# A two-layer attention and expert kernel: the setup of its weights rewritten, and filler work moved inside each batch

## The chip, the cores and the metric

The kernel runs on one core of a Trainium2 chip, in one launch. The metric is the device time of that launch in microseconds. The kernel before was timed three times: 1305.48, 1305.7 and 1305.96 us, median 1305.7.

## The reference

The input `x` is 8 batches of 512 tokens by 128 channels. Two layers are applied, each on a layer-normalized copy of the running sum:

```
xn = layernorm(x)
x  = x + attn0(xn) + moe0(xn)      # 16 heads of 64, windows of 64 tokens, 16 stored keys and values per head,
                                   # rmsnorm with gamma ahead; moe0: 8 experts silu(x Wg) * (x Wu) Wd, routing weights
                                   # from a sigmoid "zone", with a top-2 fallback, normalized
xn = layernorm(x)
x  = x + attn1(xn) + moe1(xn)      # 16 heads of 8, rope, causal over 512 tokens; moe1: 8 experts gelu(x W1 + b1) W2 + b2,
                                   # the expert with the largest gate only
```

Both softmaxes subtract a row maximum. The kernel makes it from a rough product of scores ahead of the exact one.

## The kernel before, in words

All five engines have an instruction stream of their own, written out by hand, with semaphores between them. The work is tiled as 4 tiles (`NT`) of 128 tokens by one batch of 512 tokens; `for b in range(BATCH)` runs over the 8 batches, and in each the first layer goes in two halves `a` of 8 heads and 4 experts, and the second layer in 4 groups (`NG`) of 4 heads.

**The banks.** `claims()` (L121 to L228) lists every job that takes a PSUM bank, in TensorE's order, with the semaphore and count at which the bank is free again. `bank_plan()` (L231) gives each job the bank that was claimed longest ago. There are 7, and one is held for `pv1` in part of the second layer, so a job waits for the release of the seventh job back (the sixth, with `pv1` held). `claim` (L605) is the wait in TensorE's stream.

**Setup.** SyncE issues all loads at once (L403 to L416), the weights that need work into parts of the large tile `big`. GpSimd clears small tiles, makes the scales, and then fills QS and KS, 128x6144 of bf16 each, and two rows of KS with -1 (L1017 to L1032). VectorE waits for the first loads, scales the keys by gamma (L1250), normalizes the first batch (`xn` L1097, `hn` L1128), converts constants, and splits each f32 weight into a rounded part and a remainder (`split_weights`, L1259: a cast L1265 and a subtraction L1266). TensorE folds the query and key weights of each head into one matrix (L497 to L502), and the stored keys (L503 to L508), and waits until VectorE has split the result into `aq` (L1280, L1281). From there the first batch's queries, rough scores (`rough0`), maxima (`maxima0`, `turned_maxima0`), turned `x`, routing and values follow (L613 to L627). `routing` on VectorE is a chain of 37 small steps, L1173 to L1231; its result is turned by TensorE (`turn_weights`) and copied to `wT` (L1237).

**A batch, first layer.** TensorE's order of one half is L684 to L745: `pm_scores` (L690, L691), exact scores (L701, L705), experts (`expert0`, three jobs each: weight row `wb`, `gate`, `up`), the sums over probabilities (`den`, L718, L723), `down0`, queries of the other half, `spreads0` (L663), `rough0`, `weighted_values0` (L674, L680), `out0`. VectorE's order is L1335 to L1362: `glu_fn(e)` is three instructions (L1314, L1317, L1321), the last of them writes `glc` for `down0` and frees the expert's `wb` bank; `split_h` splits the next batch's turned `hT` (L1102, L1104, L1133). ScalarE copies and exponentiates, GpSimd masks the probabilities (L1049).

**A batch, second layer.** TensorE runs a loop of 69 slots (L833). Slot n holds rough score job n (0 to 43), exact score job n - 19, and the values of what is masked by then (job n - 22). VectorE's loop (L1417) has a maximum per rough job (L1421) and, at the last slot of a group, three small steps (L1427 to L1429); one slot later TensorE turns these (L852). Other jobs are put at fixed slots by constants: the last two experts (`EXPERT_AT`), the next batch's turned `x` (`TURN_X`) and its routing product (`TURN_Z`), and VectorE's routing steps from slot 51 on (`ROUTE_AT`). After the loop come the next batch's first values and its turned weights (L860, L861).

## Time and profile before

| | |
|---|---|
| median of three runs | 1305.7 us |
| profiled execution, its own time | 1303.87 us |
| its span | 1302.1 us |
| mean granted clock of TensorE in it | 0.979 |
| busy time of TensorE | 1149.8 us (88%) |
| of its weight loads | 808.6 us (62%) |
| of VectorE | 840.6 us (65%) |
| of ScalarE | 548.0 us (42%) |
| of GpSimd | 303.3 us (23%) |

Times in the profile count from the start of the span. PE is TensorE's matmuls, PEld its weight loads, DVE VectorE, ACT ScalarE, POOL GpSimd, SPq SyncE's queue. L12 is line 12 of the kernel. A row of the timeline has the start, the time until its last instruction ended, engine, line, operation, output and inputs, and how many instructions are merged in it; in square brackets stands how long the engine was idle before it and on what it waited.

### The profile page before, as it was taken

The page shows a single profiled execution, that of the slowest core. Times are in us where ns is not written, and L with a number is a line of the kernel's source. Part 1 is how long each engine was busy: PE and PEld are TensorE (multiplying, and loading weights), DVE is VectorE, ACT ScalarE, POOL GpSimd, SP SyncE. Part 2 cuts the span into 40 slices and gives each one's busy share as a digit, 9 for nine tenths or more (in the row PEclk, how much of TensorE's full clock was granted, in tenths as well). Part 3 has the DMA queues.
Part 4 walks back from the last instruction along what each step waited for, and adds up shares of the span by engine and source line. Part 5 has one row for each costly group of instructions (what it writes and reads, how often), then busy time and mean ns, then how long its engine had stood idle before and what let it go on. Part 6 is the DMA issues. An engine that isn't in the chain of part 4 may idle for free.

```text
span 1302.1 us, 26548 instructions
## 1 busy us (share of the span) xinstructions
PE 1149.8 (88%) x10585; PEld 808.6 (62%) x10672; DVE 840.6 (65%) x1895; ACT 548.0 (42%) x985; POOL 303.3 (23%) x615
## 2 busy tenths in 40 slices
PE   2579988999899989999889997999989998899887
PEld 2457764777557774577646774477745776467753
DVE  7764587547865487645875478664876459764563
ACT  0243336433463425633364333733356432653135
POOL 6121114220250203411052101512025110431113
PEclk9889999999999999999999999999999999999899
DMA  6000030002100030000300012000300003000030
GB/s 246 18 1 3 25 71 15 19 2 72 29 27 2 1 87 24 18 2 8 81 23 18 3 49 51 11 19 1 86 16 26 3 1 87 15 18 2 29 70 10
DMA packets 34634, 41.97 MB, mean 32 GB/s; under 512 B 3560, under 2 KB 29296, under 8 KB 34480
## 3 DMA queue, kind: packets, MB, share of 16 engines
q1 hardware_dynamic: 34512, 40.27, 11.6%
q8 instruction: 85, 1.39, 0.4%
q14 instruction: 37, 0.30, 0.1%
HBM read 25.06 MB, written 15.20 MB: 31 GB/s over the span
## 4 chain that ended last, share of the span: by engine, by line
PE 65%; DVE 21%; DMA 5%; ACT 4%; issue 4%; POOL 1%; SPq 0%; DVEq 0%; POOLq 0%; ACTq 0%
PE banks L529 10%; PE banks L513 6%; PE banks L514 6%; PE banks L515 6%; PE banks L828 5%; DVE mx L1421 5%; PE banks L680 4%; PE banks L800 4%; PE banks L705 4%; PE banks L812 3%; PE banks L522 3%; DMA KS<-scratch 3%; PE banks L723 2%; ACT big L976 2%; DMA scratch<-big 2%
## 5 line engine op out<-in xcount | busy, mean ns | idle before, releaser
L1421 DVE TENSOR_REDUCE mx<-banks 128x1 f32<-128x384 f32 (+3 forms) x352 | 205.5, 633 | 52.2 <-PE banks L800 50.6
L976 ACT ACTIVATE big<-banks 128x512 f32<-128x512 f32 (+1 forms) x352 | 177.2, 560 | 131.7 <-PE banks L812 129.4
L1067 POOL TENSOR_SCALAR_AFFINE_SELECT big<-big 128x128 f32<-128x128 f32 (+2 forms) x352 | 122.2, 347 | 454.7 <-ACT big L976 445.0
L871 ACT ACTIVATE big<-banks 128x512 f32<-128x512 f32 x192 | 114.7, 598 | 175.1 <-PE banks L515 160.4
L1049 POOL TENSOR_SCALAR_AFFINE_SELECT big<-big 64x512 f32<-64x512 f32 x128 | 83.7, 654 | 314.0 <-ACT big L923 299.7
L800 PE MATMUL banks<-KS,QS 96*128 96x384 bf16 (+3 forms) x512 | 120.9, 306 | 20.3 <-DMA KS<-scratch 11.3
L812 PE MATMUL banks<-QS,KS 98*128 98x256 bf16 (+3 forms) x512 | 115.5, 305 | 1.9 <-DMA QS<-mrows 1.4
L828 PE MATMUL banks<-big 128*32 128x512 f32 (+3 forms) x1024 | 97.4, 453 | 13.4 <-POOL big L1067 13.0
L1314 DVE SCALAR_TENSOR_TENSOR glu<-act,banks 128x512 f32<-128x512 f32 x64 | 43.9, 686 | 100.1 <-ACT act L905 98.5
L1329 DVE TENSOR_TENSOR oT<-banks,spread 128x512 f32<-128x512 f32 x64 | 44.3, 692 | 93.7 <-PE banks L529 64.2
L957 ACT ACTIVATE act<-banks,small 128x512 f32<-128x512 f32 x64 | 44.0, 688 | 143.4 <-PE banks L515 143.4
L905 ACT ACTIVATE act<-banks 128x512 f32<-128x512 f32 x64 | 38.3, 598 | 155.1 <-PE banks L515 155.1
L923 ACT ACTIVATE big<-banks 64x512 f32<-64x512 f32 x128 | 75.7, 591 | 13.2 <-PE banks L705 10.5
L529 PE MATMUL banks<-wd,glc 128*128 128x128 f32 x512 | 72.3, 284 | 6.4 <-DVE glc L1321 6.4
L797 PE MATMUL banks<-mask,identb 128*128 128x128 bf16 x384 | 75.5, 224 | 0.0
L529 PEld LDWEIGHTS banks<-wd,glc 128*128 128x128 f32 x512 | 63.3, 191 | 18.4 <-DVE glc L1321 12.5
L529 PEld LDWEIGHTS banks<-w,act 128*128 128x128 f32 x512 | 66.5, 192 | 6.7 <-ACT act L957 2.3
L812 PEld LDWEIGHTS banks<-QS,KS 98*128 98x128 bf16 x512 | 45.5, 100 | 38.6 <-issue 12.8
L529 PE MATMUL banks<-w,act 128*128 128x128 f32 x512 | 68.4, 276 | 0.0
L513 PE MATMUL banks<-hTs,aq 128*128 128x512 f32 x128 | 54.0, 422 | 15.2 <-DVE gpm L1285 15.2
L1138 DVE CAST big<-big 128x512 f16<-128x512 f32 x128 | 50.2, 425 | 25.9 <-ACT big L871 25.7
L705 PE MATMUL banks<-big,hT 128*64 128x512 f32 x256 | 65.6, 592 | 0.0
(233 smaller groups left out, 2321.2 us busy)
## 6 DMA issues: line engine op xcount, KB each, us to landing
scratch<-big SPq DMA_DIRECT2D x16, 384.0 KB, 2.6
QS<-scratch SPq DMA_DIRECT2D x32, 192.0 KB, 4.1
KS<-scratch SPq DMA_DIRECT2D x32, 192.0 KB, 4.9
scratch<-big SPq DMA_DIRECT2D x16, 256.0 KB, 2.2
xin<-in_x SPq DMA_DIRECT2D x8, 256.0 KB, 2.8
x<-in_x SPq DMA_DIRECT2D x8, 256.0 KB, 3.0
scratch<-big SPq DMA_DIRECT2D x16, 128.0 KB, 1.8
out<-hn SPq DMA_DIRECT2D x8, 256.0 KB, 2.5
```

The costliest lines, as they stand in the source:

```text
L513: pe.matmul(o, w[0], m[0], start=first, stop=False, skip_group_check=True)
L514: pe.matmul(o, w[1], m[0], start=False, stop=False, skip_group_check=True)
L529: mm = pe.matmul(ysum[:, P * t:P * (t + 1)], tokens[:, P * t:P * (t + 1)], w, start=(first and t == 0), stop=last, skip_group_check=True)
L705: mm = pe.matmul(o[SEG * w:SEG * (w + 1), :].rearrange("p (h q) -> p h q", h=HH), hT[:, k:k + SEG], q32[:, :, k:k + SEG], start=False, sto ...
L800: mm = pe.matmul(o[:, w * j:w * (j + 1)], QS[0:MROW, g % LOADED, h0 + j, P * t:P * (t + 1)], KS[0:MROW, g % LOADED, h0 + j, 0:w], start=Fa ...
L812: mm = pe.matmul(o[:, w * j:w * (j + 1)], KS[0:MROW + 2, g % LOADED, h0 + j, P * i:P * (i + 1)], QS[0:MROW + 2, g % LOADED, h0 + j, P * i: ...
L828: mm = pe.matmul(o[32 * h:32 * h + 32, P * i:S], v1[:, i, GH * g + h, :], ring[:, (NEJ * g + n) % RING, w * (h - h0):w * (h - h0 + 1)], st ...
L871: scalar.activation(dst, src, ACT.Copy).then_inc(sem[done], 1)
L976: scalar.activation(ring[:, m % RING, 0:w * k], bank(b, ("scores1", m))[:, 0:w * k], ACT.Exp)\
L1049: pool.affine_select(out=block_, in_=block_, compare_op=ALU.is_ge, fill=0.0, base=0, pattern=[[0, HH], [1, SEG]], channel_multiplier=-1).t ...
L1067: pool.affine_select(out=block_, in_=block_, compare_op=ALU.is_ge, fill=0.0, base=0, pattern=[[0, k], [1, P]], channel_multiplier=-1).then ...
L1421: dve.reduce_max(mx1[:, 0, t, h0:h0 + k], bank(b, ("rough1", slot))[:, 0:w * k].rearrange("p (h k) -> p h k", h=k), AX)\
```

## The change

Constants and the order of the jobs in a batch:

```diff
-TURN_X, TURN_Z = 44, 46
+TURN_X, TURN_Z = 22, 22
+PM_AT = 62
-EXPERT_AT = {2: 6, 8: 7}
+EXPERT_AT = {5: 6, 11: 7}
# TensorE, inside a half
-                    o = claim(("pm_scores", a))
...
-                    if a == 0 and b:
+                    if a or b == 0:
+                        pm_scores(up, claim, a)
+                    else:
                         turn_out1(up_last, claim_last)
...
                     if a == 0:
                         queries(up, claim, 1, range(HH))
-                    expert0(4 * a + 2)
-                    spreads0(a)
-                    if a == 0:
+                        spreads0(0)
                         rough0(up, claim, 1)
+                        expert0(2)
+                    else:
+                        expert0(6)
+                        spreads0(1)
# TensorE, in the loop of slots
+                    if slot == PM_AT and more:
+                        pm_scores(up_next, claim_next, 0)
+                    if slot == values_slot(NG - 1) and more:
+                        values0(up_next, claim_next, 0, range(1))
...
-                    values0(up_next, claim_next, 0, range(NT))
+                    values0(up_next, claim_next, 0, range(1, NT))
# VectorE, inside a half
-                    glu_fn(4 * a + 2)
                     if a == 0:
                         maxima0(b, 1)
+                    elif more:
+                        split_h(up_next)
+                    glu_fn(4 * a + 2)
...
-                    if a and more:
-                        split_h(up_next)
                     glu_fn(4 * a + 3)
```

`claims()` and ScalarE's order follow: `tanh0(2)` comes behind the copies of the spreads, and the exponential of `pm_scores` (`pm_probs`) in slot 63. `pm_scores` and `pm_probs` are now functions with the same instructions.

The setup. The loads get a semaphore for each group and another order, and those that need work go to other places (KS, `spread`, `glc`), so that `big` holds only what is folded:

```diff
+            load("wkT", place["wkT"], "keys")
+            load("gbc", place["gbc"], "keys")
+            sp.dma_start(xin[:, :, :], x_d[0].rearrange("(t p) d -> p t d", p=P)).then_inc(sem["x_loaded"], 16)
+            load("wqT", place["wqT"], "fold")
+            load("small", small[:, :], "small")
+            load("pmkT", place["pmkT"], "fold")
+            load("mask0", place["mask0"], "masks")
+            load("selpm", place["selpm"], "masks")
+            load("wv", place["wv"], "wv")
+            load("wg", place["wg"], "wg")
...
-            sp.wait_ge(s_clear, CLEARED)
             store_rows0(upto(0), 0)
```

TensorE folds first and takes the queries one by one; ScalarE rounds:

```diff
+            fold_heads(range(HH))
...
+            fold_heads(range(HH, H))
+            pe.wait_ge(loads["small"], 16)
+            turn_x(first, claim_first)
             turn_h(first, claim_first)
...
+            for h in range(HH):
+                pe.wait_ge(s_kept, min(max(2, h + 1), 6))
+                queries(first, claim_first, 0, range(h, h + 1))
+            route_product(first, claim_first)
...
             rough0(first, claim_first, 0)
+            pe.wait_ge(s_split, 1)
+            values0(first, claim_first, 0, range(NT))
...
             turn_maxima0(first, claim_first, 0)
...
# ScalarE
+            kept(0)
+            kept(2)
+            copy(first, xT[:, :], bank(0, "xT"), "xT_made", 1, "xT_copied")
             copy(first, hT[:, :], bank(0, "hT"), "hT_made", 1, "hT_copied")
...
+            kept(1)
+            kept(3)
...
+            queries(0, 0, range(CH))
+            scalar.wait_ge(loads["wv"], 16)
+            rounded(wv[0][:, :], place["wv"], gam)
+            queries(0, 0, range(CH, HH))
+            scalar.wait_ge(loads["wg"], 16)
+            rounded(wg[0][:, :, :], blocks("wg", NE))
...
# GpSimd
-            scales(upto(0), 0, True)
-            pool.memset(QS[:, :, :, :], 0.0).then_inc(s_clear, 1)
-            pool.memset(KS[:, :, :, :], 0.0).then_inc(s_clear, 1)
...
-            pool.memset(KS[MROW:MROW + 2, :, :, :], -1.0).then_inc(s_clear, 1)
...
-            pool.wait_ge(s_set, SETUP_ALL)
+            pool.wait_ge(sem["scales0"], 1)
+            pool.tensor_tensor(sc[:, 1, :], sc[:, 0, :], half[:, :], ALU.pow).then_inc(sem["scales0"], 1)
...
             zero_windows(upto(0), None)
```

VectorE fills the 96 rows of QS at its start, scales the keys, takes the moments and four of the six steps of the scales, and from then on only makes remainders; the last of them and KS are done inside batch 0, ahead of its first `glu_fn`:

```diff
+            dve.memset(QS[0:MROW, :, :, :], 0.0).then_inc(s_rows, 1)
+            dve.wait_ge(loads["keys"], 32)
...
+            moments0(up_first)
...
+            norm0(up_first, None)
+            dve.wait_ge(s_const, 2)
+            kept(0)
+            kept(2)
+            split_h(up_first)
...
+            kept(1)
+            kept(3)
...
             queries16(up_first, 0, range(HH))
+            dve.wait_ge(s_round, 1)
+            scaled(place["wv"], gam, wv[1][:, :], raw(wv[0])).then_inc(s_split, 1)
+            remainder("wg", wg, 2)
+            split_x(up_first)
+            route_zone(0)
             maxima0(0, 0)
             turned_maxima0(0, 0)
...
+            remainder("wu", wu, 3)
...
                 if b:
                     add_output(upto(b - 1))
+                else:
+                    remainder("w1", w1, 4)
...
+                    dve.memset(KS[0:MROW, :, :, :], 0.0).then_inc(s_minus, 1)
+                    dve.memset(KS[MROW:MROW + 2, :, :, :], -1.0).then_inc(s_minus, 1)
+                    dve.wait_ge(loads["layer1"], 16 * 4)
```

`kept(n)` on ScalarE rounds one folded bank into the upper part of `aq` and on VectorE makes its lower part; `rounded` is one ScalarE copy, `remainder` one VectorE subtraction.

## Rows read from the trace of the kernel before

**Rows 1.** Starts of the copy to wT, first and last of eight.

```profile
L1237 DVE COPY wT<-banks x8: 404/408/413, 72.1 to 1145.6; 24x512 bf16<-24x512 bf16 x8
```

**Rows 2.** Windows: stretch, length, busy us by engine, granted clock, DMA share, GB/s.

```profile
core 0: us, PE busy (x) PEld busy (x) DVE busy (x) ACT busy (x) POOL busy (x), PEclk, DMA share, GB/s
10.70:24.30 13.60, 7.01 (x64) 6.93 (x64) 13.60 (x5) 0.00 (x0) 13.48 (x5) 1.00 0.97 373
67.30:74.20 6.90, 2.57 (x8) 1.22 (x11) 4.91 (x28) 0.04 (x1) 0.00 (x0) 0.51 0.01 2
225.00:378.40 153.40, 142.13 (x1316) 100.04 (x1327) 101.39 (x236) 68.60 (x124) 35.72 (x75) 0.99 0.11 28
```

**Rows 3.** Timeline of the setup, 8 to 26 us.

```profile
8.41 5.22 POOL L1025 MEMSET QS<- 128x6144 bf16 x1
9.38 1.23 DVE L1250 TENSOR_TENSOR big<-big 128x1024 f32<-128x1024 f32 x1 [4.46 <-DMA big<-in_selpm]
10.64 13.68 DVE L1097 TENSOR_SCALAR xn<-xin,mv,sc 128x128 f32<-128x128 f32 x4
...
24.57 1.11 PE L522 MATMUL banks<-small,hn 128*128 128x128 f32 x4 [6.80 <-DVE hn L1128]
```

**Rows 4.** Timeline of the setup, 40 to 75 us.

```profile
40.91 0.79 PE L513 MATMUL banks<-hTs,aq 128*128 128x512 f32 x1 [15.23 <-DVE gpm L1285]
...
50.13 0.43 DVE L1138 CAST big<-big 128x512 f16<-128x512 f32 x1 [0.28 <-ACT big L871]
...
55.20 0.42 DVE L1160 COPY gmT<-banks 16x512 bf16<-16x512 bf16 x1 [0.64 <-PE banks L522]
...
63.56 0.19 DVE L1191 TENSOR_TENSOR rt<-rt 128x32 f32<-128x32 f32 x1 [0.48 <-ACT rt L889]
...
71.41 0.58 PE L522 MATMUL banks<-identb,wpx 128*128 128x128 bf16 x4 [6.14 <-DVE wpx L1231]
...
74.06 0.44 PE L701 MATMUL banks<-QS,neg 98*64 98x512 bf16 x2
```

**Rows 5.** Groups by line and shape: busy us, mean ns of one; ScalarE's from the page.

```profile
L871 ACT ACTIVATE big<-banks 128x512 f32<-128x512 f32 x192 | 114.7, 598 | 175.1 <-PE banks L515 160.4
...
L1265 DVE CAST wg<-big 128x1024 fp32r<-128x1024 f32 x1 | 0.7, 695 | 0.0
...
L1104 DVE TENSOR_TENSOR hTs<-hT,hTs 128x512 fp32r<-128x512 f32 x1 | 0.7, 693 | 0.0
...
L1102 DVE CAST hTs<-hT 128x512 fp32r<-128x512 f32 x1 | 0.4, 427 | 0.0
```

**Rows 6.** DMA issues of the setup: KB, us from issue to landing.

```profile
big<-in_pmkT SPq DMA_DIRECT2D x1, 128.0 KB, 4.9
```

**Rows 7.** Timeline of batch 0, 75 to 86 us.

```profile
76.20 6.14 POOL L1049 TENSOR_SCALAR_AFFINE_SELECT big<-big 64x512 f32<-64x512 f32 x8 [11.39 <-ACT big L923]
...
81.03 0.69 DVE L1314 SCALAR_TENSOR_TENSOR glu<-act,banks 128x512 f32<-128x512 f32 x1 [7.33 <-ACT act L905]
...
84.28 1.16 PE L529 MATMUL banks<-wd,glc 128*128 128x128 f32 x8
```

**Rows 8.** TensorE's waits in one batch, 225.0 to 378.4: us in total, times, longest.

```profile
PE banks L522 <- DVE mpx L1429: 3.0, 2, 1.6
...
PE banks L555 <- DVE glc L1321: 1.1, 1, 1.1
...
PE banks L529 <- DVE glc L1321: 0.8, 1, 0.8
```

**Rows 9.** Timeline of the same batch, second half, 281 to 285 us.

```profile
282.29 0.69 DVE L1321 TENSOR_TENSOR glc<-glu,banks 128x512 f32<-128x512 f32 x1
...
283.03 0.31 PEld L674 LDWEIGHTS banks<-ppm,pmv 32*128 32x128 f32 x8 [0.22 <-DVE glc L1321]
```

**Rows 10.** Timeline of the same batch, from slot 46 to the end of the slots.

```profile
361.34 0.95 PE L586 MATMUL banks<-small,xT 128*128 128x8 f32 x8
...
376.95 0.19 DVE L1231 TENSOR_TENSOR wpx<-rt,wpx 128x32 bf16<-128x32 f32 x1
...
377.55 0.40 PE L522 MATMUL banks<-identb,wpx 128*128 128x128 bf16 x4
```

More of the change, by code:

```diff
@@ L611, in claiming, with fold_heads @@
                 return claim
-            first, claim_first = upto(0), claiming(0)
-            turn_h(first, claim_first)
-            pe.wait_ge(s_set, SETUP_FIRST)
-            queries(first, claim_first, 0, range(HH))
+            def fold_heads(heads):
+                for h in heads:
+                    r, c = DH0 * (h % 2), h // 2
+                    rows = slice(r, r + DH0)
+                    mm = pe.matmul(banks[:, fold[2 * (h % 2) + c // 4], P * (c % 4):P * (c % 4) + P], place["wqT"][rows, P * c:P * c + P],
+                                   place["wkT"][rows, P * c:P * c + P], start=True, stop=True)
+                mm.then_inc(s_folded, 1)
@@ new lines, in _ @@
+            first, claim_first = upto(0), claiming(0)
+            pe.wait_ge(loads["fold"], 32)
+            pe.wait_ge(s_scaled, 1)
+            fold_heads(range(HH))
+            for h in range(H):
+                r, c = DH0 * (h % 2), h // 2
+                rows = slice(r, r + DH0)
+                mm = pe.matmul(banks[:, fold[4 + h % 2], PM * c:PM * (c + 1)], place["wqT"][rows, P * c:P * c + P],
+                               place["pmkT"][rows, PM * h:PM * (h + 1)], start=True, stop=True)
@@ L889, in route_exp, with rounded, kept @@
                 scalar.activation(rt[:, 6, :, :], rt[:, 4, :, :], ACT.Exp, scale=1.0 / 0.3).then_inc(sem["route_exp"], 1)
-            first = upto(0)
-            copy(first, hT[:, :], bank(0, "hT"), "hT_made", 1, "hT_copied")
-            queries(0, 0, range(HH))
-            copy(first, xT[:, :], bank(0, "xT"), "xT_made", 1, "xT_copied")
+            def rounded(dst, src, scale=1.0):
+                scalar.activation(dst, src, ACT.Copy, scale=scale).then_inc(s_round, 1)
+            def kept(n):
+                first = HH * (n % 2) + n // 2
+                scalar.activation(aq[0][:, first:HH * (n % 2 + 1):2, :], banks[:, fold[n], :].rearrange("p (a b) -> p a b", a=4),
+                                  ACT.Copy, scale=gam8).then_inc(s_upper, 1)
@@ L913, in _ @@
                 for a in range(2):
[L914 to L916 removed]
+                    if a or b == 0:
+                        pm_probs(b, a)
+                    else:
                         copy(upto(b - 1), ocT, bank(b - 1, "ocT"), "ocT_made", 1, "ocT_copied")
@@ L977, in _ @@
                             .then_inc(sem["probs1_made"], 1)
+                    if slot == PM_AT + 1 and more:
+                        pm_probs(b + 1, 0)
                     for g in range(NG):
@@ L1268, in _, with scaled @@
-            dve.wait_ge(s_second, 16 * len(staged_second))
-            prepare(dve.tensor_copy(mask1[:, :], place["mask1"]))
-            prepare(dve.tensor_scalar(place["wv"], place["wv"], gam, None, ALU.mult))
-            prepare(dve.tensor_copy(selw[:, :, :], place["selw"].rearrange("p (a b) -> p a b", a=NE)))
-            split_weights("wv", wv)
-            split_weights("wg", wg)
-            split_h(up_first)
-            dve.wait_ge(s_setpe, 2)
-            for n in range(4):
-                src = banks[:, fold[n], :].rearrange("p (a b) -> p a b", a=4)
+            def scaled(src, scale, lo, hi):
+                return dve.scalar_tensor_tensor(lo, src, scale, hi, ALU.mult, ALU.subtract)
@@ L1295, in _ @@
-            split_weights("qk1", qk1)
-            assert done[0] == SETUP_ALL
-            route_zone(0)
+            remainder("wu", wu, 3)
+            dve.wait_ge(loads["layer0"], 16 * 7)
             route_distance(up_first)
```

259 lines of the change are left out of this document (146 added, 113 removed).

## The prediction

> **What bounds the kernel now.** I read four views in this order: the starts of one instruction that occurs once a batch, the windows of the stages, the timeline of the setup, and TensorE's waits inside one batch. The copy of the turned weights starts at 72.1 us for the first batch and at 1145.6 for the last [rows 1]: setup 72.1, then seven periods of 153.4, then a last batch of 156.5. Inside a period TensorE is busy for 142.1 of 153.4 us [rows 2], so a batch can give back some of its 11.3 us of waits and no more. The setup is another matter: VectorE is its bound. It wants to scale and normalize from 10.6 us on, and four `xn` instructions take 13.68 us, because GpSimd fills QS and KS at that time, 5.22 us a fill [rows 3]. VectorE's conversions then run alone until TensorE may start the queries at 40.91 [rows 4].
>
> **The setup, after.** VectorE now fills the 96 rows of QS itself. No row shows a VectorE fill. The bounds are two elements per cycle, by the slope of its casts (0.427 for 512 columns, 0.695 for 1024 [rows 5], so 3.4 us for 6144), and one per cycle, by the slope of its two-input operation (0.693 for 512, 1.23 for 1024 [rows 3, 5], so 6.5 us). I take 6.5: GpSimd's fill of 6144 16-bit elements took 5.22 [rows 3], 0.85 ns each, no sign that narrow elements go in pairs. The Trainium skill ("VectorE: DVE Perf Modes", section "Zero memsets can be issued as uint32 (trn2)") says a fill costs one cycle an element whatever the type, but that one of zeros may go as 4-byte words. By its first half the sum is the one below; by its second half the two fills of zeros would cost half, the one of -1 not.
>
> The path: the fill from 0.8 to 7.3; the keys scaled (1.23 [rows 3]) to 8.6; folding 7.0 us of TensorE [rows 2] to 15.7, with its operands there (pmkT lands 4.9 us after an issue at about 3 us [rows 6]). Moments, scales, `xn` and `hn` lie beside the folding; so do GpSimd's window fills, which can hold `hn` up to about 15, before TensorE asks for it. Two turns at 1.11 each [rows 3] reach 17.9, ScalarE's copy 0.6 [rows 5], the split 0.43 + 0.69 [rows 5] and releases 19.8. Queries took from 40.91 to the last cast at 50.56 [rows 4]: so 19.8 to 29.5. ScalarE's rounding of wv sits between the fourth and fifth copy, an estimate of 1.0 us that TensorE's slower first queries cover; its other roundings come behind the eighth copy, where it was idle. VectorE then has four things ahead of the maxima: the rests of wv and wg (1.23 each), the split of x (1.15), three routing steps (0.7): 33.8. Maxima and their turn took 5.1, from 50.56 to 55.62 [rows 4]: 38.9. The rest of wu (1.23), two steps and two exponentials (0.9): 41.1. The routing chain took 7.85 (63.56 to 71.41), or 7.2 without the operation that one of GpSimd's fills held; now they are over by then: 48.3. From that turn to the first scores 2.65 [rows 4]: **51.0, against 74.06, so -23.1 us**. The moved loads cost the queue the same half microsecond an issue and end as before; the removed waits of the queue have nothing behind them that was late.
>
> **Batch 0.** The work on w1, qk1 and KS has gone between the moments and the first gated product, on VectorE. That engine is through with the moments at 50.7, the rests take 1.23 + 0.9 to 52.9, and two fills of 6144 elements (96 rows with 0, two rows with -1; GpSimd's fill shows time by columns) 13.0 to 65.9. Before, the first product started 7.0 us after the first scores (81.03 against 74.06) [rows 4, 7], so 58.0 now; the engine is 7.9 late. What is queued behind the fills is that product, and TensorE waits for it at the down projection: needed 10.2 us after the first scores (84.28) [rows 7], at 61.2, and ready at 65.9 + 2.2 = 68.2. **+7.0 us**, a wait in place of one removed. With fills of 3.4 us it would be 0.8; without fills nothing.
>
> **The clock.** TensorE stood for 6.14 us before 71.41 [rows 4] and the granted clock was 0.51 in 67.3 to 74.2 [rows 2], the level of 1.2 GHz, so it had 2.8 us at half speed after that restart. Now there are two such restarts, after 12 and after 7 us: one more costs 1.4 us, a longer stretch at the first an estimated 1.1. **+2.5 us** (from 0 to 6).
>
> **In every batch.** (a) `rough0` of the second half moves ahead of expert 2. Its first product waits 1.1 us for `glc` [rows 8], because its bank is the one that expert 2 used. After the change the seventh bank back belongs to a copied query; spreads and casts are done. **-1.1 x 8 = -9.0**. Expert 2's product now comes behind the maxima on VectorE, and the next job that needs its bank is some 5 us away.
> (b) `split_h` moves ahead of the product of expert 6. It leaves the way of the last expert's product, for which TensorE waits 0.8 us [rows 8]; that wait goes. But expert 6's `glc` ends at 282.98, and TensorE's weighted values start at 283.03 with the weight load already held by it [rows 9]: the first of their four banks is the seventh back, expert 6's weight bank. The split's 1.5 us ahead of it come out as a wait of 1.2. **+0.4 x 7 = +3.0**.
> (c) Turning x and the routing product go to slot 22, where TensorE waits 1.6 us, the longest of its waits, for VectorE's maxima [rows 8]. Turn 0.6, ScalarE's copy 0.7, product 0.95 [rows 10] are 2.4 with releases, in one slot: the turn of the maxima comes 0.8 later than now. In slots 44 and 46 they leave; the turn hid ScalarE's copy of `ov`, so only the product's 0.95 is gained. At the end `pm_scores` (0.9) and one tile of values (0.7) move into the last waits, worth 1.0 there. But VectorE's routing chain ends at 377.14 and TensorE turns its result at 377.55 [rows 10]: 0.4 of slack, and after it the output's normalization. I count 0.7 of the 1.0. 0.8 - 0.95 - 0.7 = **-0.8 x 7 = -5.6**. The experts at slots 5 and 11 cost nothing and bring nothing: VectorE's reductions bound slots 0 to 21; were that cover gone, an expert would cost its 2.6 us.
>
> **The sum:** -23.1 + 7.0 + 2.5 - 9.0 + 3.0 - 5.6 = -25.2. The profiled execution took 1303.9 (span 1302.1), the median of the runs is 1305.7, and I set the sum against the median: **1280.5 us**.
>
> **The rivals.** *Fills at two elements a cycle:* the wait in batch 0 is 0.8, and with it goes one restart: 1280.5 - 6.2 - 2.5 - 0.6 (folding starts when its operands land) = 1271. For: the casts; against: GpSimd's fill. *Only the zero fills at half their time* (the skill's second half, above): the fill of KS with 0 takes 3.4, the wait 3.9: 1277. Nothing in the trace shows such words.
> *A VectorE fill locks GpSimd out.* GpSimd's fills held VectorE's `xn` for 13.68 us [rows 3]. If it works both ways, the eight selects of batch 0 (6.14 us [rows 7]) start after the fills, at 65.9; the sums over the probabilities end at 74 where my product is ready at 68.2: 1286. The Trainium skill ("SBUF — State Buffer", "Who interferes with whom") says a VectorE operation with at most one SBUF input outside its two-port modes doesn't contend; the row that shows a lock has an operation with one input in SBUF and one output there, which a fill is not, and I give the lock a small chance.
> *The split costs nothing at the weighted values* (another bank stands free): both waits of (b) are gone, -0.8 x 7 in place of +3.0: 1272. *The moves inside the batch bring nothing*, since each filler meets a wait of its own: without the -11.6: 1292.
> *Slower:* at slot 22 the routing product waits for ScalarE in the same slot, and VectorE's steps for it and its late bank let the reductions fall behind, so that the wait for the maxima comes again behind the fillers. Then 2.2 and the split's 1.5 are paid in full in seven batches, 26, and nothing is gained there: 1305.7 - 13.6 + 26 = 1318. It decides from 13.6 / 7 = 1.9 us a batch. Against it: VectorE has gaps between slots 26 and 35, and the product's bank comes up again six claims later. That the setup is not in fact shorter can be left out: the three GpSimd fills are gone from it.
>
> **How the numbers follow.** Forecast 0.40; fills at two a cycle 0.15; zero fills at half 0.10; lock 0.10; free split 0.10; nothing from the batch moves 0.10; slower 0.03; anything else 0.02. The range leaves out the slower case and the tails: with the clock's 0 to 6 and two us for landings and releases it runs from 1264 to 1294. About 0.2% (2.6 us) is what a measurement tells from no change here; only the last two cases can lie there or above: faster 0.96, same 0.01, slower 0.03.
>
> **What would show it.** First scores near 51 us; a VectorE fill of 6.5 us, two of them before the first product of batch 0, TensorE waiting about 7 us there; no wait before `rough0` of the second half; a new wait of about 1.2 us before the weighted values of the second half in seven batches and none in the last; the turn of the weights no longer behind TensorE's values but behind VectorE's last routing step. The forecast is wrong if the fills take 3.4, if the first scores come after 56, or if the period is outside 151.5 to 153.

## The result and the profile after

The changed kernel takes 1261.7 us, median of four runs (1258.0 to 1262.8); the kernel before took 1305.6 in the same comparison. The ratio is 0.9661, 95% interval 0.9646 to 0.9675: 44 us less. The forecast was 1280.5 with a range from 1264: the sign held, but the gain came out 18.7 us larger, and the time lies below that range. The profiled execution took 1262.79 us (span 1261.1, mean granted clock 0.978), so it stands about 1 us above its median, and the one of before 2 us below.

The copy to wT, as in [rows 1]:

```profile
L1326 DVE COPY wT<-banks x8: 402/402/411, 47.9 to 1107.0; 24x512 bf16<-24x512 bf16 x8
```

Setup 24.2 us shorter, seven periods of 151.3 on average in place of 153.4, and a last batch of 154.1 in place of 156.5. The timeline of the setup, to set beside [rows 3, 4]:

```profile
1.49 2.62 DVE L1347 MEMSET QS<- 96x3072 uint32 x1 [1.49 <-PEq L1575]
4.69 1.23 DVE L1350 TENSOR_TENSOR big<-big 128x1024 f32<-128x1024 f32 x1 [0.58 <-DMA big<-in_gbc]
8.19 2.08 PE L640 MATMUL banks<-big 64*128 64x128 f32 x16 [8.19 <-DMA big<-in_pmkT]
10.15 4.02 POOL L1114 MEMSET big<- 64x1024 f32 x4
10.23 2.05 DVE L1217 TENSOR_SCALAR hn<-xn,sc 128x128 f32<-128x128 f32 x4
16.23 1.06 PE L536 MATMUL banks<-small,hn 128*128 128x128 f32 x4
19.26 0.76 PE L527 MATMUL banks<-hTs,aq 128*128 128x512 f32 x1 [1.97 <-DVE hTs L1193]
37.56 0.42 DVE L1249 COPY gmT<-banks 16x512 bf16<-16x512 bf16 x1 [0.64 <-PE banks L536]
47.22 0.58 PE L536 MATMUL banks<-identb,wpx 128*128 128x128 bf16 x4 [9.76 <-DVE wpx L1320]
49.87 0.64 PE L742 MATMUL banks<-QS,neg 98*64 98x512 bf16 x2
```

The first row is the surprise: the fill of 96 x 6144 bf16 zeros is issued as 3072 words of 32 bits. The keys are scaled by 5.9 us and not by 8.6, yet folding starts at 8.2 (forecast 8.6), because TensorE waits for the load of pmkT (third row). From there on the path runs as forecast: queries at 19.3 (19.8), first scores at 49.9 (51.0). Batch 0, to set beside [rows 7]:

```profile
52.00 2.62 DVE L1432 MEMSET KS<- 96x3072 uint32 x1 [0.70 <-DVE qk L1429]
53.06 6.14 POOL L1146 TENSOR_SCALAR_AFFINE_SELECT big<-big 64x512 f32<-64x512 f32 x8 [38.88 <-ACT big L1019]
55.95 5.18 DVE L1433 MEMSET KS<- 2x6144 bf16 x1 [1.34 <-issue]
61.16 0.69 DVE L1404 SCALAR_TENSOR_TENSOR glu<-act,banks 128x512 f32<-128x512 f32 x1
63.42 1.16 PE L543 MATMUL banks<-wd,glc 128*128 128x128 f32 x8 [2.21 <-DVE glc L1411]
```

The fill of -1 keeps its 6144 16-bit elements. The length of its row, 5.18 us, is not all that it costs: VectorE is idle for 1.34 us between the two fills with nothing that it waits for, and for 0.70 ahead of the first. These gaps go with the fill behind them: over all fifteen kernels that fill here they are 0.59 to 0.70 ahead of 3072 elements and 1.33 to 1.34 ahead of 6144, while the next instruction follows the second fill within 0.03 us. So I count the gap with its fill: 3.32 us for 3072 elements and 6.51 for 6144, a difference of 1.04 ns for each. This is a reading of the gaps; the experiment on the fills bears it out. GpSimd's selects run in their 6.14 us beside both fills: no lock. TensorE's wait at the down projection is 2.2 us, not 7.0.

Windows of one batch, that of 203.75 us, none of it at half clock. The eight stretches are: wT copy to first scores, first reciprocal to the weighted values, second reciprocal to the second weighted values, these to x1, x1 to the first maximum of the second half, first to twelfth maximum, 23rd to 34th, 44th to the last exponential.

```profile
core 0: us, PE busy (x) PEld busy (x) DVE busy (x) ACT busy (x) POOL busy (x), PEclk, DMA share, GB/s
203.75:204.54 0.79, 0.56 (x5) 0.42 (x5) 0.79 (x5) 0.23 (x1) 0.00 (x0) 1.00 0.00 0
216.13:228.14 12.01, 12.01 (x150) 9.55 (x151) 8.66 (x20) 7.45 (x13) 0.08 (x1) 1.00 0.01 1
256.34:260.80 4.46, 3.49 (x46) 2.67 (x45) 4.23 (x8) 2.58 (x5) 0.00 (x0) 1.00 0.02 4
260.80:274.35 13.55, 13.55 (x133) 11.87 (x135) 4.75 (x8) 1.87 (x4) 2.02 (x3) 1.00 0.00 1
274.35:301.74 27.39, 24.55 (x209) 20.12 (x211) 21.73 (x55) 10.26 (x16) 1.27 (x2) 1.00 0.34 89
301.74:308.54 6.80, 6.50 (x50) 5.07 (x48) 6.66 (x15) 1.83 (x3) 0.00 (x0) 1.00 0.38 55
316.23:326.82 10.59, 9.40 (x89) 4.97 (x90) 8.07 (x19) 5.32 (x11) 3.78 (x11) 1.00 0.18 41
334.28:346.26 11.98, 10.01 (x94) 4.05 (x93) 8.20 (x32) 9.79 (x24) 6.01 (x18) 1.00 0.08 25
```

The same eight of the same batch in the kernel before:

```profile
224.99:226.39 1.40, 1.39 (x8) 0.70 (x7) 1.37 (x9) 0.68 (x2) 0.00 (x0) 1.00 0.00 0
237.99:251.30 13.31, 12.19 (x151) 9.47 (x151) 9.37 (x18) 7.45 (x13) 0.06 (x1) 1.00 0.01 2
279.51:283.03 3.52, 3.49 (x46) 2.67 (x45) 3.00 (x5) 1.64 (x4) 0.00 (x0) 1.00 0.02 5
283.03:297.80 14.77, 13.98 (x133) 11.87 (x135) 6.10 (x11) 2.81 (x6) 2.01 (x3) 1.00 0.00 1
297.80:326.74 28.94, 26.72 (x214) 21.94 (x216) 21.73 (x54) 10.25 (x16) 1.27 (x2) 0.94 0.34 88
326.74:333.89 7.15, 5.82 (x44) 4.51 (x43) 6.85 (x15) 2.66 (x3) 0.00 (x0) 1.00 0.24 36
341.64:351.41 9.77, 8.54 (x81) 4.28 (x83) 7.35 (x16) 5.08 (x10) 3.49 (x10) 1.00 0.18 44
358.87:371.66 12.79, 11.25 (x106) 5.42 (x105) 8.85 (x35) 10.49 (x25) 5.96 (x19) 1.00 0.08 24
```

Read down the second column: -0.61, -1.30, +0.94, -1.22, then a stretch whose clock differs, then the maxima, +0.82, -0.81. Stretches not shown agree to 0.06. The fifth row differs by 1.5 us because before's has a granted clock of 0.94. The sixth is 7.15 here, but 7.56 on the average of before's seven full batches, and 6.80 to 6.91 in all seven after. TensorE's waits of the changed batch, for [rows 8]:

```profile
PE banks L848 <- DMA KS<-scratch: 1.6, 1, 1.6
PE banks L848 <- DVE mpx L1529: 1.1, 1, 1.1
PE banks L720 <- DVE glc L1411: 1.0, 1, 1.0
PE banks L600 <- ACT xT L923: 0.8, 1, 0.8
```

The wait ahead of `rough0` is gone. New are the third, ahead of the weighted values, and the fourth, in slot 22.

### The profile page after: what moved, and what is told of

Its sections match the earlier page's. It is cut to its first block, busy times and chain, and to the rows that moved or that the text cites. A ratio compares the mean times of both kernels' runs of the same rounds, so it can differ in the third digit from the quotient of the medians.

```text
span 1261.1 us, 26550 instructions
## 1 busy us (share of the span) xinstructions
PE 1147.4 (91%) x10577; PEld 809.9 (64%) x10672; DVE 825.5 (65%) x1886; ACT 556.4 (44%) x1001; POOL 287.2 (23%) x608
## 4 chain that ended last, share of the span: by engine, by line
PE 60%; DVE 25%; ACT 6%; issue 5%; DMA 4%; SPq 0%; POOL 0%; DVEq 0%; POOLq 0%; ACTq 0%
PE banks L543 12%; DVE mx L1521 7%; PE banks L527 7%; PE banks L528 6%; PE banks L529 6%; PE banks L726 5%; PE banks L876 4%; PE banks L860 3%; PE banks L536 3%; PE banks L848 3%; PE banks L746 3%; ACT big L1019 2%; DMA KS<-scratch 2%; PE banks L720 1%; DVE glu L1407 1%
## 5 line engine op out<-in xcount | busy, mean ns | idle before, releaser
L543 PE MATMUL banks<-wo,oT 128*128 128x128 f32 x512 | 63.9, 278 | 0.0
```

What stands on the lines that cost most here:

```text
L543: mm = pe.matmul(ysum[:, P * t:P * (t + 1)], tokens[:, P * t:P * (t + 1)], w, start=(first and t == 0), stop=last, skip_group_check=True)
```

## The experiments

All times are beside runs of the kernel before on the same chip (its medians 1305.7 to 1306.3). "Against after" is the difference of the ratios times 1306. As the interval of one ratio is 1.5 to 3.5 us to either side, such a difference is good to 2 to 4 us, so that those of 3 us or less are not clear of the error by themselves; the stretches of a trace repeat to 0.05 us.

| kernel | median, us | ratio, 95% interval | against after |
|---|---|---|---|
| setup alone | 1287.9 | 0.9856, 0.9836 to 0.9875 | +25.5 |
| moves alone | 1281.6 | 0.9809, 0.9791 to 0.9826 | +19.3 |
| split between | 1259.4 | 0.9639, 0.9617 to 0.9661 | -2.9 |
| fill as words | 1259.7 | 0.9645, 0.9619 to 0.9671 | -2.1 |
| experts back | 1271.2 | 0.9740, 0.9720 to 0.9760 | +10.3 |
| split back | 1265.9 | 0.9691, 0.9672 to 0.9710 | +3.9 |
| routing product later | 1260.7 | 0.9657, 0.9635 to 0.9678 | -0.5 |
| rough scores back | 1270.4 | 0.9732, 0.9708 to 0.9757 | +9.3 |
| fills later, split between | 1258.9 | 0.9641, 0.9629 to 0.9654 | -2.6 |
| turn back | 1268.7 | 0.9707, 0.9692 to 0.9721 | +6.0 |
| first scores back | 1265.1 | 0.9694, 0.9668 to 0.9720 | +4.3 |
| the ninth, waits filled | 1248.1 | 0.9546, 0.9522 to 0.9569 | -15.0 |
| before, waits filled | 1303.8 | 0.9985, 0.9972 to 0.9998 | |
| after, waits filled | 1258.1 | 0.9636, 0.9614 to 0.9657 | -3.3 |
| the same, experts back | 1261.7 | 0.9668, 0.9646 to 0.9691 | +0.9 |
| the same, split back | 1259.0 | 0.9643, 0.9620 to 0.9667 | -2.4 |

### The two halves of the change

The setup alone is the changed kernel with this and the rest of the moves undone (bank order, and the order of TensorE, ScalarE and VectorE in the batch); the moves alone are the kernel before with all of them:

```diff
-TURN_X, TURN_Z = 22, 22
-EXPERT_AT = {5: 6, 11: 7}
+TURN_X, TURN_Z = 44, 46
+EXPERT_AT = {2: 6, 8: 7}
```

> The kernel after the change with every move inside the batches undone: only the rewritten setup is left, with the two VectorE fills in batch 0. Theory (the traces of before and after added up): the setup gives 24 us, batch 0 gives back about 3 us, so the time is near 1284 us (1281 to 1287) and the wT copy of batch 0 starts at 47.9 us; seven periods stay at 153.4 us as before. Rival (the setup was mis-sized, the moves are worth little): 1266 to 1272 us.

> The kernel before the change with the moves inside the batches alone, the old setup kept. Theory: the moves are worth some 2.5 us in each of the seven full periods and 2.4 us in the last batch, 20 us in all, so about 1285 us (1281 to 1289). Rival (the moves bring less and the setup more; the prediction's terms gave 11.6 us for them): 1294 us. With the first kernel of this call the two savings must add up to the 44 us of the whole change, to within 2 us, if neither part needs the other.

18.3 and 24.5 us, together 42.8: neither half needs the other. The moves reach the theory, and are twice the 11.6 that the prediction gave them. The setup alone stays 4 us short of its theory: its first batch gives back 6.2 us from copy to copy (159.1 against 152.9), not 3, and 4.9 of them lie in the two stretches with the fills. Against the changed kernel, 1.5 of these 4.9 and another 1.6 between the 23rd and the 34th maximum come with two stretches of 3.4 us at half clock (from 63.5 and 169.3), so that the profile accounts for the difference.

### The fills

```diff
-                    dve.memset(KS[MROW:MROW + 2, :, :, :], -1.0).then_inc(s_minus, 1)
+                    words = KS[MROW:MROW + 2, :, :, :].rearrange("p n h t -> p (n h t)").bitcast(F32)
+                    dve.memset(words, MINUS_PAIR).then_inc(s_minus, 1)
```

MINUS_PAIR is -1.0058441162109375, whose bits are two bf16 values of -1.

> The kernel after the change with the fill of the two -1 rows issued as 3072 words of 32 bits that hold the pair of bf16 values, not 6144 elements of 16 bits. Theory (the fill costs by element count, 0.85 ns each, whatever the type): it takes 2.62 us instead of 5.18, TensorE's 2.2 us wait in front of the first down product of batch 0 goes, and the time is about 1259.5 us. Rival (it costs by bytes, or the compiler had already widened it): 5.2 us again, 1261.7 us.

```profile
56.30 2.62 DVE L1436 MEMSET KS<- 2x3072 f32 x1 [0.70 <-issue]
```

The row has the theory's 2.62, its gap is 0.70 in place of 1.34, and TensorE's wait is gone. The first gated product starts 8.09 us behind the first scores in place of 11.29: 3.20 less. Gap and row together lose 3.19 (6.51 to 3.32); the rows alone lose 2.56, too little for it. (The kernel that fills later, below, starts this product no earlier, at 8.10.) So 0.85 ns an element, as the theory has it, is the price of the row only. The part of batch 0 from the wT copy to its first weighted values falls from 28.3 to 26.0 us, and the whole runs agree (2.1 us less, within the error). The price of a fill goes by elements, not by bytes.

### The split and the experts

```diff
-                    elif more:
-                        split_h(up_next)
                     glu_fn(4 * a + 2)
+                    if a and more:
+                        split_h(up_next)
                     normalize0(a, 0)
```

> The kernel after the change with split_h of the next batch put behind the gated product of expert 6, just ahead of the first normalisation, where VectorE was idle for over 2 us in the trace. Theory (the 0.94 us that TensorE waits in front of the second head half's weighted values is the bank of expert 6, freed late because split_h stands ahead of it): that wait goes, 7 x 0.9 = 6 us less, so about 1256 us. Rival (the split is then late for the normalisation, and the wait only moves behind the weighted values): 1261 to 1262 us, with a new wait at the output product.

The stretch to the weighted values is 3.52 us in all seven batches, and the next one stays 13.55: the wait was expert 6's bank. But of the 6.6 us only 3 arrive. The rest goes where nothing was edited: 1.5 us in batch 0 with a stretch at half clock from 64.6, and 4.7 in one batch that takes 15.3 us from the 23rd to the 34th maximum, with a new wait of 1.7 for the rows of QS and the granted clock at 0.50 for 10.2 us behind it; other stretches are a little shorter. The opposite edit puts `split_h` back where it was:

```diff
-                    elif more:
-                        split_h(up_next)
...
+                    if a and more:
+                        split_h(up_next)
                     glu_fn(4 * a + 3)
```

> The kernel after the change with split_h of the next batch back behind the last normalisation, as before. Theory (the traces: the stretch up to the weighted values of the second head half 4.46 to 3.52 us, the one behind it 13.55 to 14.77): a loss of 0.29 x 7 = 2 us, 1263.5 us. Rival, which is the step of the prediction (the move costs 0.4 a batch): a gain of 3 us, 1258.7 us.

The stretches are 3.54 and 14.76, so 0.28 us a batch lost, 2 us in all; measured are 4. The sign is the theory's, and by the stretches, which repeat in all seven batches, the prediction's step is refuted.

```diff
-EXPERT_AT = {5: 6, 11: 7}
+EXPERT_AT = {2: 6, 8: 7}
```

> The kernel after the change with the two fillers of the second half put back, hidden products of experts 6 and 7 at slots 2 and 8 instead of 5 and 11, all else as changed. Theory (the move closes gaps of VectorE in the first eleven slots: 7.15 to 7.9 us before, 6.80 after): the stretch from the first to the twelfth maximum of the second half takes 7.7 us again, 0.9 x 7 = 6 us in all, so about 1267.5 us. Rival, which is the step of the prediction (the move costs nothing and brings nothing, the shorter stretch comes from the other moves): 1261 to 1262 us, and 6.80 us stay.

The stretch to the twelfth maximum is 7.1 to 7.9 us in six batches, 9.5 in one that waits for a load. The prediction's "cost nothing and bring nothing" falls. The total is larger than the stretches' 5 us (0.73 x 7, without the load); a later pair takes that up. The reason can be read in VectorE's timeline of the same batch, with the waits filled; first with slots 2 and 8:

```profile
298.01 1.89 DVE L1526 TENSOR_REDUCE mx<-banks 128x4 f32<-128x512 f32 x3
300.39 3.15 DVE L1526 TENSOR_REDUCE mx<-banks 128x1 f32<-128x384 f32 x6 [0.49 <-PE banks L853]
303.69 1.29 DVE L1526 TENSOR_REDUCE mx<-banks 128x1 f32<-128x512 f32 x2 [0.16 <-PE banks L853]
```

TensorE at the same time, with expert 6 from 298.16 on:

```profile
297.27 0.39 PE L853 MATMUL banks<-KS,QS 96*128 96x128 bf16 x4 [1.43 <-DMA KS<-scratch]
298.16 0.38 PE L827 MATMUL banks<-gmT,selw 128*128 128x512 bf16 x1
300.02 0.33 PE L853 MATMUL banks<-KS,QS 96*128 96x384 bf16 x1
```

VectorE with slots 5 and 11:

```profile
300.03 6.13 DVE L1526 TENSOR_REDUCE mx<-banks 128x4 f32<-128x512 f32 x11
```

TensorE has waited 1.43 us for a load of KS and starts its rough scores only 0.7 us ahead of VectorE's first maximum. The expert behind slot 2 keeps the next rough score until 300.02; VectorE has three reductions in hand, which end at 299.90, and runs dry. Behind slot 5 it has more in hand and does eleven in one piece.

### The rough scores, the first scores and slot 22

Spreads, rough scores and maxima again behind expert 2, on TensorE as follows and likewise on ScalarE and VectorE:

```diff
-                        spreads0(0)
-                        rough0(up, claim, 1)
-                        expert0(2)
-                    else:
-                        expert0(6)
-                        spreads0(1)
+                    expert0(4 * a + 2)
+                    spreads0(a)
+                    if a == 0:
+                        rough0(up, claim, 1)
```

> The kernel after the change with expert 2 (and 6) again ahead of the spreads and of the rough scores of the second head half, on TensorE, ScalarE and VectorE. Theory (part (a) of the prediction, in the traces 13.31 to 12.01 us from the first reciprocal to the weighted values): 1.3 x 8 = 10 us more, 1272 us. Rival (the gain of that stretch was of another move, or is taken back later in the batch): below 1266 us.

```profile
PE banks L567 <- DVE glc L1404: 1.1, 1, 1.1
```

The old wait is back, the stretch is 13.31 in batches 1 to 7, and the time 9.3 us more, where theory said 10 and the prediction 9. Next, the first pm scores and the first value tile back in their old places:

```diff
-                    if slot == PM_AT and more:
-                        pm_scores(up_next, claim_next, 0)
-                    if slot == values_slot(NG - 1) and more:
-                        values0(up_next, claim_next, 0, range(1))
...
-                    values0(up_next, claim_next, 0, range(1, NT))
+                    values0(up_next, claim_next, 0, range(NT))
```

> The kernel after the change with the first pm scores and the first value tile of the next batch back at the batch's start and behind the slots. Theory (the prediction's part (c), end of batch): the stretch from the copy of wT to the first scores takes 1.40 us instead of 0.79, 0.6 x 7 = 4.3 us in all, 1266 us. Rival (what moves out of the start only fills a wait elsewhere): 1261 to 1263 us.

1.40 us again in place of 0.79, and 4.3 us more, as the theory had it. Then the routing product two slots later:

```diff
-TURN_X, TURN_Z = 22, 22
+TURN_X, TURN_Z = 22, 24
```

> The kernel after the change with the routing product of the next batch in slot 24, two slots behind the turn of x, not in the same slot 22. Theory (TensorE waits 0.8 us in slot 22 for ScalarE's copy of xT, and loses it because VectorE then has nothing): the stretch from the 23rd to the 34th maximum takes 9.8 instead of 10.6 us at full clock, 0.8 x 7 = 5.6 us less, about 1256 us. Rival (that stretch is bound by VectorE or by a transfer, and the wait only lies beside it): 1261 to 1262 us.

The rival holds: the stretch stays 10.6 us, as the wait for xT is replaced by one of 1.1 us for VectorE's maxima, which it had covered. The 0.8 is TensorE's extra work in that stretch, not the wait. With the pair back in slots 44 and 46:

```diff
-TURN_X, TURN_Z = 22, 22
+TURN_X, TURN_Z = 44, 46
```

> The kernel after the change with the turn of x and the routing product of the next batch back in slots 44 and 46. Theory (the prediction's part (c): the pair costs 0.8 in slot 22 and gives 0.8 to 0.95 in the tail): the stretch from the 23rd to the 34th maximum takes 9.8 instead of 10.6 us, the one from the 44th maximum to the last exponential 12.8 instead of 12.0, the time stays within 1 us, 1261 to 1263 us. Rival (the tail is short for another reason, the scores and the value tile moved into it): 12.0 us stay, 1256 us.

```profile
315.55:325.16 9.61, 8.04 (x75) 3.78 (x75) 7.83 (x18) 5.08 (x10) 3.81 (x11) 1.00 0.17 45
332.62:345.41 12.79, 11.53 (x108) 5.43 (x100) 8.58 (x33) 10.14 (x24) 5.99 (x18) 1.00 0.08 24
```

Both stretches are the theory's, one for the other. The time is not: 6 us more. It lies where nothing was edited, from x1 to the twelfth maximum, 256.4 us over seven batches against 247.2; two batches there wait for loads.

### The clock

The ninth kernel joins the later split with KS filled in the second head half of batch 0:

```diff
-                    dve.wait_ge(s_split, 6)
-                    dve.wait_ge(s_const, 6)
-                    dve.memset(KS[0:MROW, :, :, :], 0.0).then_inc(s_minus, 1)
-                    dve.memset(KS[MROW:MROW + 2, :, :, :], -1.0).then_inc(s_minus, 1)
                     dve.wait_ge(loads["layer1"], 16 * 4)
                 for a in range(2):
+                    if a and b == 0:
+                        dve.wait_ge(s_split, 6)
+                        dve.wait_ge(s_const, 6)
+                        dve.memset(KS[0:MROW, :, :, :], 0.0).then_inc(s_minus, 1)
+                        dve.memset(KS[MROW:MROW + 2, :, :, :], -1.0).then_inc(s_minus, 1)
                     glu_fn(4 * a)
```

> The kernel after the change with two edits that aim at beating both: split_h between the gated product of expert 6 and the first normalisation, and the two fills of KS in batch 0 behind the first head half, where VectorE is idle for 9.6 us. Theory: the stretch from the first scores of batch 0 to the weighted values falls from 26.3 to about 23.6 us (2.7 us), the wait ahead of the weighted values of each second head half goes (0.94 x 7 = 6.6 us): 1252 to 1253 us, less what the transfers of the second half take back. Rival (the earlier arrival is given back in front of the loads of KS and QS and in stretches at half clock, as it seems to be in the kernel with the split alone): 1257 us.

The stages did what was wanted (26.0 us in batch 0, 3.50 before the weighted values), and the rival has the time. From x1 to the first maximum it takes 28.5 to 29.0 us in six full batches and 30.7 in one, where undisturbed it is 27.4. Two neighbouring windows of one batch:

```profile
274.99:278.40 3.41, 2.63 (x20) 2.19 (x19) 2.20 (x8) 1.20 (x3) 0.00 (x0) 1.00 0.00 0
278.40:281.80 3.40, 3.00 (x12) 2.36 (x11) 1.80 (x6) 1.94 (x3) 0.00 (x0) 0.51 0.00 0
```

In the first TensorE waits 0.78 us for the copy of the turned x1; in the second, after it, the granted clock is at its lower level, 1.2 GHz. The same wait of 0.78 us stands in every full batch of the kernel before, the changed kernel and this one; a stretch at half clock follows it ahead of the first maximum in two, four and seven of the seven. So I filled the two waits behind the turn of x1 with products that are overwritten:

```diff
                 o = claim("z1")
+                for _ in range(3):
+                    pe.matmul(o, identb[:, :], mask1[:, :], start=True, stop=True)
                 pe.wait_ge(sem["x1T_copied"], up("x1T_copied", 1))
...
-                turn(claim("pick"), lambda t: rt[:, 5:10, :, :].rearrange("p a t e -> p (a t e)")[:, NE * t:NE * t + P],
+                o = claim("pick")
+                for _ in range(2):
+                    pe.matmul(o, identb[:, :], mask1[:, :], start=True, stop=True)
+                turn(o, lambda t: rt[:, 5:10, :, :].rearrange("p a t e -> p (a t e)")[:, NE * t:NE * t + P],
```

> The kernel with the later fills and the split between, and five products more in each batch, of the bf16 identity with mask1 (512 columns each), three in the bank of z1 while TensorE waits 0.8 us for the copy of the turned x1, two in the bank of the picked experts while it waits 0.4 to 0.5 us; their results are overwritten. Theory (the stretch of 3.4 us at half clock that falls behind these two waits in seven of seven batches, and makes the stretch up to the first maximum of the second half 28.5 to 28.9 instead of 27.4 us, comes from the low activity there): it is gone in most batches, 27.4 us, about 1.2 x 7 = 8 us less, 1251 us. Rival (the clock does not depend on these waits): the half-clock stretches stay in six or seven batches, 1258 to 1260 us.

```profile
273.00:276.40 3.40, 3.36 (x24) 2.39 (x23) 2.22 (x8) 1.19 (x3) 0.00 (x0) 1.00 0.00 0
276.40:279.80 3.40, 3.40 (x18) 2.58 (x17) 2.85 (x5) 1.28 (x1) 0.00 (x0) 1.00 0.00 0
```

1248.1 us, the fastest of all, 13.6 below the changed kernel's median. The stretch from x1 is 27.2 us in five batches, the other two wait longer for a load, and in the seven full batches no stretch at half clock lies behind these waits. In this kernel five useless products in each batch pay. The Trainium skill ("TensorE: Matmul & The Clock Gate", section "Loop structure matters more than you think") puts the drop down to a long DMA wait between the products; here it came behind waits of 0.78 and 0.40 us, for a copy and for VectorE. Whether these stretches are a cost of the change alone, the last four kernels tell; they have this edit on the kernels before and after, and on the latter also the two edits shown above for the experts and the split:

> The kernel before the change with the same five overwritten products in the two waits behind the turn of x1, nothing else. Theory (the stretches at half clock that stand behind these waits cost both kernels; each of before's batches has one, there or in slots 22 to 33): about 1.5 us in the batches whose stretch stands there, 3 of the 7 full batches have one in the part up to the first maximum; 4 to 8 us less than before, 1298 to 1302 us. Rival (only the changed kernel pays for these waits, the whole 11 us are a debt of the change): 1305 to 1306 us.

> The kernel after the change with the five overwritten products, its fills and its split as changed. Theory (the fill of the two waits is worth about as much here as on top of the later fills and the split between, 11 us): 1251 to 1254 us; against the same edit on the kernel before, 46 to 50 us less. Rival (the gain needed the other two edits): 1257 to 1260 us.

> As the kernel before it in this call, with the hidden products of experts 6 and 7 back at slots 2 and 8. Theory (the move is worth about 0.9 us in each of seven batches in the stretch to the twelfth maximum, and the 9.5 us seen without the filled waits had some 3 us of clock in them): 6 to 7 us more than that kernel, with 7.3 to 7.9 us for the stretch. Rival (the whole 9.5 us are the move's own): 9 to 10 us more.

> As the second kernel of this call, with split_h back behind the last normalisation. Theory (0.28 us net a batch): 2 us more than that kernel. Rival (4 us, as measured without the filled waits): 4 us more.

The edit gives 2.0 us to before and 3.3 to after, the latter no more than the error. So the change is worth 46 us with it and 44 without: the half-clock stretches behind these two waits are no part of the miss that can be measured. On the kernel before, the 4 to 8 us of my theory did not come; it counted three such stretches where the profile has two. On top of the ninth kernel the edit gave 12.4 us, and my theory of an equal worth falls. The part from x1 to the first maximum shows most of the difference: over seven batches the edit takes 3.5 us from it in the kernel before, 5.8 in the changed one and 10.2 in the ninth, which had such a stretch in every batch. The profiled execution of the changed kernel with the edit, at 1264.1 us the slowest of its five, gives its 5.8 back: 3.2 in the stretch to the twelfth maximum, where two batches wait for rows of QS, and 2.5 in the last batch. Three stretches at half clock stand in slots 22 to 33, as many as without the edit. With the waits filled, the stretch to the twelfth maximum is 7.6 to 7.9 us in all seven batches with the experts back; the experts are worth 4.2 us and the split 0.9, where the unfilled pair gave 10.3 and 3.9. The stretches (5 to 7 us and 2 us) lie between; the two whole times are too uncertain to tell theory from rival. What decides in which batch a half-clock stretch or a late load falls stays open; it moves a single comparison by several us.

## Why the prediction came out 18.7 us short

Against the profile, term by term; the stretches at full clock times their number:

| step of the prediction | predicted | measured |
|---|---|---|
| setup | -23.1 | -24.2 |
| batch 0: fills 7.0, clock 2.5 | +9.5 | +3.3 |
| (a) rough scores | -9.0 | -1.30 x 8 = -10.4 |
| (b) split | +3.0 | (0.94 - 1.22) x 7 = -2.0 |
| experts' slots | 0 | (6.83 - 7.56) x 7 = -5.1 |
| (c) slot 22, tail, end | -5.6 | (0.82 - 0.81 - 0.61) x 7 = -4.2 |
| sum | -25.2 | -42.6 |

The +3.3 is the first batch's 28.26 us to its weighted values less before's 26.23, and the 1.3 that (a) takes from it added back. By the experiment with words 2.3 of it is the wait for the fills. The other 1.0 comes with the clock: it was granted at 0.50 from 38.5 to 52.2 us, 2.3 us of that behind the first scores. Of the 17.4 us between the two sums, 6.2 are batch 0, 5.1 the experts' slots, 5.0 the split, 2.5 the setup and (a), and (c) takes 1.4 back; the remaining 1.3 is that the medians differ by more than the sum. The spans differ by 41.0, so clock and loads, as far as no row has them, took back about 1.6; the medians differ by 43.9.

**Right.** The setup, 1.1 us off, and its path from the folding on. Its first step was wrong without harm: the fill of QS took half of what was said, and folding started at 8.2 instead of 8.6 only because the load of pmkT landed then; that the two lie close is luck. (a), to 0.2 us a batch. The wait ahead of the weighted values: said to be 1.2 and to come from expert 6's bank; the weight load waited 1.16, the product 0.97. In (c) slot 22 (+0.8 said, +0.82), the tail (-0.95, -0.81), and that VectorE bounds the end: the 0.6 gained shows at the batch's start, as 1.0 of work moved out less a wait of 0.4 for the output's normalisation.

**Failed: "two fills of 6144 elements 13.0".** Only one had 6144. That one took 6.51 us with its gap, just what the slope of the two-input operation had given; the zeros went as 3072 words in 3.32, so the two took 9.8. The term was mis-sized by its count of elements, not by its price. Put into the prediction's own reckoning, that gives a wait of 3.8 us, and this is the rival with 0.10 (3.9): the Trainium skill ("VectorE: DVE Perf Modes", section "Zero memsets can be issued as uint32 (trn2)") has it, and the trace agrees (96x3072 uint32). TensorE waited 2.2, since the fills began 1.4 us behind the first scores instead of 1.9, and TensorE itself, at half clock until 52.2, came to the down projection 11.3 us behind them instead of 10.2.

**Failed: the clock's +2.5, "now there are two such restarts".** There was one. The clock was granted at 0.50 in one piece of 13.7 us around TensorE's wait of 9.76, where the kernel before has two pieces of 6.8, and it stayed at 1.00 behind the wait of 2.2. The cost was about 1.0, inside the stated 0 to 6.

**Failed: "the experts at slots 5 and 11 cost nothing and bring nothing: VectorE's reductions bound slots 0 to 21".** They do so only once TensorE is ahead. In the first slots it is not, since it waits for KS until shortly before VectorE's first maximum; with the experts back at slots 2 and 8 VectorE is idle for 0.49 and 0.16 us. A busy share near full is no cover: 6.85 of 7.15 us left 0.3 to gain, and up to 1.0 in other batches.

**Failed: (b), +0.4 a batch.** The new wait was right, the old one undersized. I took the row of TensorE's wait at the last expert's product, 0.8 [rows 8], for the whole of what leaves; the stretch behind the weighted values shrank by 1.22. With the split put back it grew by 1.22 again. The rows of the weight loads have the whole. The first two are of the kernel before, at `rough0` and at the last expert's product, the third of the changed kernel at the weighted values:

```profile
247.88 0.23 PEld L555 LDWEIGHTS banks<-gpm,hT 128*128 128x128 f16 x4 [1.31 <-DVE glc L1321]
296.60 0.97 PEld L529 LDWEIGHTS banks<-wd,glc 128*128 128x128 f32 x8 [1.23 <-DVE glc L1321]
260.80 0.31 PEld L720 LDWEIGHTS banks<-ppm,pmv 32*128 32x128 f32 x8 [1.16 <-DVE glc L1411]
```

1.31 and 1.23 are what the stretches lost, 1.30 and 1.22; the product's rows say 1.1 and 0.8. The third, less the 0.22 that the weight load waited there before [rows 9], is the 0.94 gained. With these three the prediction would have had +0.94 - 1.23 = -0.3 a batch for (b), the right sign, and (a) to 0.01.

**Rivals.** That nothing from the batch moves is refuted by the moves alone, 24.5 us. The zero fills at half came true as a mechanism; its 1277 was still 15 us too high, for the other terms. No lock between VectorE's and GpSimd's fills: the selects ran beside both. The free split is refuted in the changed kernel, and the experiment that made it free brought 3 us. The slow case at slot 22 did not come: the maxima kept their pace. Two of the prediction's signs of being wrong came: the period was 151.3 on average, below 151.5, and one fill took 3.3.

## What to carry to other kernels

An engine that is busy nearly all of a stretch can still bound it only from some point on; look at where its first idle gap stands before calling a filler's place free. To price a wait of TensorE, take the gap of the weight load where it is longer than the product's: here it was the one that the stretches followed, three times to 0.01 us. Look at the idle time ahead of a long instruction too: if nothing is waited for, it can be part of its cost. Fill in elements as wide as the value allows. Where TensorE has two short waits near one another, look at the granted clock of the windows behind them, and compare small edits by the stretches of the trace, since the whole time moves by several us with the place of such stretches.

## What was not expected of the hardware

The compiled program fills zeros in 32-bit words. A VectorE fill shows a row of 2.62 us for 3072 elements and of 5.18 for 6144, with 0.70 and 1.34 us of idle time ahead that belong to it; GpSimd's fills of 6144 follow one another every 5.2 us with no such gap. Stretches of 3.4 us at 1.2 GHz came behind waits as short as 0.8 us, cost 0.9 to 1.7 us each, and those behind the two waits went when five 512-column products filled them; the batches that had none had the same waits. With every edit the loads of KS and QS landed a little earlier or later, and in batch 2 of every kernel with the new setup TensorE waited 2.2 to 4.1 us for KS (3.35 in the changed kernel, 1.6 in the batch before). Why that batch stays open.
